# Rows that carry their own weight, a sum made by DMA, and slot lists inverted in batches

## The chip, the cores and the metric

The kernel runs on one core of a Trainium2 chip. The metric is device time in microseconds for one execution, from the first instruction to the last; lower is better. TensorE (PE) does matmuls and transposes, VectorE (DVE) and ScalarE (ACT) the element-wise work, GpSimd (POOL) issues the indirect DMAs (gathers and scatters by a list of rows), SyncE (SP) the plain ones.

## The reference

Four layers run over 6250 nodes of 256 features and 200000 edges, each with a residual: a graph attention layer, a mixture of 8 experts with 2 per token, a graph convolution in both directions, and a mixture of 8 experts with 1 per token and a capacity. What the change touches are the two mixtures and the step between:

```python
# mixture 1: two experts per token, weights from a softmax over the two logits
top_vals, top_idx = jax.lax.top_k(logits, 2);  w = softmax(top_vals)
for e in range(8):
    h = gelu(xn @ W1[e] + b1[e]);  y = y + (h @ W2[e] + b2[e]) * w_full[..., e, None]
x = x + y
# graph convolution: layer norm, two projections, scaled by degree roots
# mixture 2: argmax expert, position in the expert's queue, dropped beyond the capacity
y_tok = ybuf[idx, pos_g] * (prb * kept)[:, None];  x = x + y_tok
```

## The kernel before

Nodes lie in 49 tiles of 128 rows (6272 rows with padding); most stages work in 7 groups of 7 tiles. The residual `x_res` stays on chip through the mixtures.

`project_nodes` normalises a tile, multiplies it with the router and writes the normalised rows to DRAM (`T.xn`, or one half of `T.pair` in the second mixture). In the first mixture SP also fills 12.8 MB of `T.y1` with zeros, in 25 transfers.

`route` picks the experts and gives each choice of each token a slot: a slot is a lane (0 to 127) of one of 112 tiles in the first mixture, 64 in the second. The list "slot to token" is the inverse of "token to slot". It is built by matmuls of one-hots: for each of the 98 (or 49) columns of choices, VectorE writes a float32 one-hot of the lane (128 wide) and one of the tile (112 or 64 wide) that holds the token's number, and TensorE adds their product to `pi` in PSUM (L2344 to L2350, L2394 to L2400). In the second mixture POOL writes a third one-hot with the row's weight (L2373 to L2378), so that the weight of each slot comes out too. From `pi` follow the lists `src_of` (row to gather) and `dst_of` (row to write).

`experts` runs over groups of slots: 56 groups of 256 in the first mixture, 16 of 512 in the second. Each engine runs its own list of steps and meets the others at semaphores. In step (tick) t TensorE does hidden(t-1), turn(t), outs(t-1) and, in the first mixture, a side job that counts edges for the next stage (`DenseTables`): turn transposes the gathered rows `xr`, which has two buffers, hidden and outs are the two matmuls. VectorE copies the turned rows, adds the bias to the product of outs (L2562) and then, in the first mixture, writes two pairs of bf16 one-hots of the side job (L773). SP loads the group's weights as soon as the group two before has left PSUM. POOL's list is one queue in program order: in turn t it issues take(t), the gather of the side job, and put(t-2). take(t) waits until the turn of group t-2 has read the buffer, and, in the second mixture alone, until group t-2 is finished, since there `finish` (L2566) still reads the gathered residual. put(t) scatters the rows of group t after each part of them is ready.

In the first mixture put writes plain rows of `T.y1`. `combine_and_split` (L1642) then loads both rows of each token, ScalarE weights them (`weigh`, L1727), VectorE adds them to `x_res` (`add`, L1786), computes the statistics (L1791), normalises (L1805), TensorE transposes (L1851) and projects (L1863), ScalarE scales the products into `z` (L1746), VectorE adds them to the residual (L1814, L1817), and both cut `z` into three bf16 pieces. ScalarE's order in step s is root(s), piece 0 of s-1, weigh(s+1), piece 1 of s-1, products(s), piece 2 of s-1.

Of the kernel before, what the change touches and what calls it, by code (L numbers as in the profile page):

```python
# [19 lines left out]
P = 128  # L20
# [3 lines left out]
ZCOLS = 1024  # L24
# [252 lines left out]
def project_nodes(k, S, C, tag, x_res, rhs, n_out, out_sb, xn_all=None, affine=None, zeroed=(), xn_rows=None, stored=None, keep=None):  # L277
# [15 lines left out]
    zm = k.sem(f"{tag}_slot_zeros_ready") if zeroed else None  # L293
    zs = k.sem(f"{tag}_slots_zeroed") if zeroed else None
    with ExitStack() as ctx:
        zf = k.sb(ctx, f"{tag}_slot_zeros", [P, ZCOLS]) if zeroed else None
# [14 lines left out]
        @block.sync  # L311
        def _(sp):
            if keep is not None:
                keep.copies(sp)
            if zeroed:
                sp.wait_ge(zm, 1)
                filled = zero_fill(sp, zeroed, zf, zs)
            if xn_all is not None:
                for g in range(S.NT // GROUP):
                    at = slice(g * GROUP, (g + 1) * GROUP)  # L320
                    sp.wait_ge(ev, (g + 1) * GROUP)
                    sp.dma_start(xn_rows.rearrange("(i p) d -> p i d", p=P)[:, at, :], xn_all[:, at, :]).then_inc(xs, 16)
            if zeroed:
                sp.wait_ge(zs, filled)

        @block.gpsimd
        def _(pool):
            if zeroed:
                pool.memset(zf[:, :], 0.0).then_inc(zm, 1)
# [1298 lines left out]
def zero_fill(eng, bufs, zf, sem):  # L1628

    n = 0  # L1630
    for buf in bufs:
        flat = buf.rearrange("(p r) d -> p (r d)", p=P)
        for at in range(0, flat.shape[1], ZCOLS):
            w = min(ZCOLS, flat.shape[1] - at)
            eng.dma_start(flat[:, at:at + w], zf[:, 0:w]).then_inc(sem, 16)
            n += 16
    return n

def combine_and_split(k, S, C, T, weight, rows, x_res, z, zb3):  # L1642
# [11 lines left out]
    gt = k.sems("mid_rows_taken", NG)  # L1654
    wd = k.sem("mid_rows_weighted")
    xa = k.sem("mid_rows_added")
# [12 lines left out]
    xs = k.sem("residual_stored")  # L1669
    with ExitStack() as ctx:  # L1670
        deg = k.sb(ctx, "degree_root", [P, 2, S.NT])
        y = k.sb(ctx, "mid_taken", [P, 2, 2, GROUP, W])
# [9 lines left out]
        po = k.ps(ctx, "mid_products_ps", [P, 2, 512])  # L1682
# [7 lines left out]

        @block.sync
        def _(sp):
            def load(g):
                if g >= 2:
                    sp.wait_ge(xa, 2 * (g - 1))
                for n in range(2):
                    own = rows[n * S.ROWS:(n + 1) * S.ROWS, :].rearrange("(i p) d -> p i d", p=P)
                    sp.dma_start(y[:, g % 2, n, :, :], own[:, at(g), :]).then_inc(gt[g], 16)

            def store(g):  # L1700
                out = slice(g * GROUP * P, (g + 1) * GROUP * P)
                sp.wait_ge(xo, (2 * GROUP + 1) * (g + 1))
                sp.dma_start(T.x[out, :].rearrange("(i p) d -> p i d", p=P), x_res[:, at(g), :]).then_inc(xs, 16)
                sp.wait_ge(pc, 3 * g + 3)
# [3 lines left out]
            for g in range(2):  # L1708
                load(g)
            for g in range(NG):  # L1710
                if g + 2 < NG:
                    load(g + 2)
                if g >= 1:
                    store(g - 1)
            store(NG - 1)
# [5 lines left out]
        def _(act):  # L1721
            def weigh(g):
                act.wait_ge(gt[g], 32)
                for n in range(2):
                    for t in tiles(g):
                        v = y[:, g % 2, n, t % GROUP, :]
                        last = nc.scalar.activation(v, v, ACT.Copy, scale=weight[:, n, t:t + 1])  # L1727
                    last.then_inc(wd, 1)

# [8 lines left out]
            def products(g):  # L1738
                turned(g * GROUP)
                for t in tiles(g):  # L1740
# [3 lines left out]
                    for a in range(2):  # L1744
                        half = slice(a * P, (a + 1) * P)
                        last = nc.scalar.activation(z[:, t, half], po[:, t % 2, half], ACT.Copy, scale=C.dinv[:, a, t:t + 1])  # L1746
# [16 lines left out]
            weigh(0)  # L1763
            act.wait_ge(dv, 1)
            for s in range(NG + 1):
# [12 lines left out]

        @block.vector
        def _(dve):  # L1780
            def add(g):
                for n in range(2):
                    dve.wait_ge(wd, 2 * g + n + 1)
                    if n:
                        dve.wait_ge(xa, 2 * g + n)
                    dve.tensor_tensor(x_res[:, at(g), :], x_res[:, at(g), :], y[:, g % 2, n, :, :], ALU.add).then_inc(xa, 1)  # L1786

            def statistics(g):
                dve.wait_ge(xa, 2 * g + 2)
# [18 lines left out]
            def residual(g):  # L1808
                steps = 2 * GROUP + 1
                dve.wait_ge(ev, (g + 1) * GROUP)  # L1810
                for t in tiles(g):
                    for a in range(2):
                        half = slice(a * P, (a + 1) * P)
# [947 lines left out]
```

## Time and profile before

| what | us |
|---|---|
| median of 3 runs (5192.62 to 5199.15) | 5198.66 |
| the profiled execution | 5202.1 |
| its span, first to last instruction | 5200.3 |
| first routing and its projection (2363 to 2530) | 167 |
| first experts loop (2530 to 3094) | 564 |
| between the loops (3094 to 3294) | 200 |
| second routing and its projection (4585 to 4712) | 127 |
| second experts loop (4712 to the end) | 488 |

The rows below come from one profiled execution. Times are microseconds from the span's start unless marked ns; "idle ... <-" names what ended an engine's wait. PE is TensorE's matmul, PEld its weight load; PEclk is the share of its full clock that was granted.

### The profile page before, as it was taken

The page shows a single profiled execution, that of the slowest core. Times are in us where ns is not written, and L with a number is a line of the kernel's source. Part 1 is how long each engine was busy: PE and PEld are TensorE (multiplying, and loading weights), DVE is VectorE, ACT ScalarE, POOL GpSimd, SP SyncE. Part 2 cuts the span into 40 slices and gives each one's busy share as a digit, 9 for nine tenths or more (in the row PEclk, how much of TensorE's full clock was granted, in tenths as well). Part 3 has the DMA queues.
Part 4 walks back from the last instruction along what each step waited for, and adds up shares of the span by engine and source line. Part 5 has one row for each costly group of instructions (what it writes and reads, how often), then busy time and mean ns, then how long its engine had stood idle before and what let it go on. Part 6 is the DMA issues. An engine that isn't in the chain of part 4 may idle for free. (4 is left out here: it accounts for less than half of the span.)

```text
span 5200.3 us, 88580 instructions
## 1 busy us (share of the span) xinstructions
PE 4158.8 (80%) x27702; PEld 3045.5 (59%) x27703; DVE 3492.6 (67%) x7758; ACT 1649.0 (32%) x2854; POOL 2208.2 (42%) x2243
## 2 busy tenths in 40 slices
PE   3477777777777777765799974699999999958999
PEld 2355555555555555544588863466666666656887
DVE  6366666666666666678655558899998999764444
ACT  1233333333333333313122227333333333231111
POOL 1377777777777777740366640000000000024222
PEclk9678777778787778775899987799999999957999
DMA  4766666666666666644366553365656555463332
GB/s 123 189 167 169 166 170 165 170 165 171 165 171 164 172 163 172 163 116 168 103 203 197 200 177 119 82 95 88 96 86 96 86 94 89 77 197 107 128 127 91
DMA packets 947049, 733.73 MB, mean 141 GB/s; under 512 B 703416, under 2 KB 832243, under 8 KB 944775
## 3 DMA queue, kind: packets, MB, share of 16 engines
q1 hardware_dynamic: 833979, 427.19, 33.3%
q0 software_dynamic: 106192, 296.20, 21.2%
q10 hardware_dynamic: 6652, 7.32, 0.4%
q8 instruction: 143, 2.34, 0.2%
q14 instruction: 83, 0.68, 0.1%
HBM read 485.36 MB, written 92.34 MB: 111 GB/s over the span
## 5 line engine op out<-in xcount | busy, mean ns | idle before, releaser
L1289 POOL DMA_INDIRECT gat_rows<-h_rows,gat_sources x1664 | 1578.0, 948 | 509.3 <-issue 485.3
L1527 PE MATMUL gat_sum_ps<-gat_rows,gat_onehot 128*128 128x265 f32 x3328 | 1169.5, 510 | 2.8 <-DVE gat_rows L1419 2.4
L1527 PEld LDWEIGHTS gat_sum_ps<-gat_rows,gat_onehot 128*128 128x128 f32 x3328 | 793.9, 251 | 189.8 <-issue 4.3
L2056 ACT CAST gnn_z<-build_ps 128x392 bf16<-128x392 f32 x992 | 478.9, 485 | 753.7 <-PE build_ps L2071 753.7
L1998 DVE TENSOR_TENSOR onehot_low<-dense_codes,dense_iota_bf 128x2048 bf16<-128x2048 bf16 x496 | 602.9, 1216 | 2.7 <-PE build_ps L2071 2.7
L2103 PE MATMUL front_ps<-x_res_wide,front_rows 128*128 128x392 bf16 x2976 | 571.9, 329 | 0.0
L2081 PE MATMUL back_ps<-zb_pieces,gnn_z 128*128 128x384 bf16 x3038 | 565.0, 326 | 0.0
L1977 POOL DMA_INDIRECT front_rows<-zf_piece_rows,vrow_nodes x62 | 72.9, 1175 | 1137.8 <-PE front_ps L2103 1127.7
L1419 DVE TENSOR_TENSOR gat_rows<-gat_rows,gat_numerators_ps 128x1024 f32<-128x1024 f32 x416 | 501.9, 1207 | 0.0
L2514 PE MATMUL moe_hidden_ps<-moe_rows_T,moe_w 128*128 128x256 f32 (+1 forms) x1408 | 460.7, 483 | 4.4 <-DMA moe_b<-in_L_ffn_b 2.1
L1365 DVE TENSOR_TENSOR_SCAN gat_running<-gat_flags,gat_turned_ps 128x128 f32<-128x128 f32 x104 | 43.7, 420 | 606.2 <-PE gat_turned_ps L1500 606.2
L2071 PEld LDWEIGHTS build_ps<-onehot_high,onehot_low 128*128 128x128 bf16 x7936 | 349.4, 98 | 167.0 <-issue 37.5
L2524 PE MATMUL moe_out_ps<-moe_w,moe_hidden 128*128 128x256 f32 x1920 | 433.2, 383 | 12.3 <-ACT moe_hidden L2541 11.9
L2514 PEld LDWEIGHTS moe_hidden_ps<-moe_rows_T,moe_w 128*128 128x128 f32 x1408 | 379.2, 323 | 71.5 <-issue 13.1
L1439 DVE TENSOR_TENSOR x_res_wide<-x_res_wide,gat_sum_ps 128x265 f32 x832 | 355.5, 427 | 92.1 <-DVE x_res_wide L1439 86.7
L2071 PE MATMUL build_ps<-onehot_high,onehot_low 128*128 128x49 bf16 x7936 | 369.2, 187 | 43.4 <-DVE onehot_high L1998 42.8
L2524 PEld LDWEIGHTS moe_out_ps<-moe_w,moe_hidden 128*128 128x128 f32 x1920 | 359.5, 190 | 74.2 <-issue 25.2
L2541 ACT ACTIVATE moe_hidden<-moe_hidden_ps,moe_b 128x256 f32<-128x256 f32 (+1 forms) x352 | 194.1, 551 | 566.2 <-PE moe_hidden_ps L2514 566.2
L2081 PEld LDWEIGHTS back_ps<-zb_pieces,gnn_z 128*128 128x128 bf16 x3038 | 264.2, 97 | 143.6 <-issue 1.2
L2103 PEld LDWEIGHTS front_ps<-x_res_wide,front_rows 128*128 128x128 bf16 x2976 | 254.8, 97 | 139.6 <-issue 0.7
L2010 DVE TENSOR_TENSOR gnn_z<-gnn_z,front_ps 128x392 f32<-128x392 f32 x496 | 276.0, 556 | 71.4 <-PE front_ps L2103 70.6
L1307 ACT ACTIVATE gat_numerators_ps<-gat_exponents 128x128 f32<-128x128 f32 x104 | 29.3, 281 | 849.9 <-DVE gat_exponents L1412 629.3
(370 smaller groups left out, 5490.6 us busy)
## 6 DMA issues: line engine op xcount, KB each, us to landing
moe_w<-in_L_ffn_W SPq DMA_DIRECT2D x112, 512.0 KB
gat_targets<-gat_step_targets SPq DMA_DIRECT2D x104, 512.0 KB
moe_w<-in_L_ffn_w SPq DMA_DIRECT2D x32, 1024.0 KB
gat_rows<-h_rows,gat_sources POOLq DMA_INDIRECT x1664
gat_flags<-gat_tile_flags SPq DMA_DIRECT2D x104, 128.0 KB
mid_taken<-moe_rows_out SPq DMA_DIRECT2D x14, 896.0 KB, 7.3
moe_rows_out<-moe_slot_zeros SPq DMA_DIRECT2D x24, 512.0 KB
moe_b<-in_L_ffn_b SPq DMA_DIRECT2D x72, 128.0 KB
```

The lines of the kernel that those rows point to most:

```text
L1289: pool.indirect_dma_start(out=g[:, b, t, :], out_offset=None, in_=T.h[:, :], in_offset=bass.IndirectOffsetOnAxis(ap=idx[:, b, t:t + 1], ax ...
L1419: dve.tensor_tensor(rows[:, :, :, 0:HD], rows[:, :, :, 0:HD], pW[:, n * PART:(n + 1) * PART, :].unsqueeze(3).to_broadcast([P, PART, H, HD] ...
L1439: dve.tensor_tensor(window(w), window(w), po[:, s % BANKS, 0:W], ALU.add).then_inc(ad, 1)
L1527: last = pe.matmul(po[:, s % BANKS, 0:W], o[:, b, s * SUB + t, :], g[:, b, s * SUB + t, :], start=t == 0, stop=t == SUB - 1)
L1998: last = dve.tensor_tensor(out[:, n, :, :, :], ct[:, k % SLOTS, a, at].rearrange("p (u t) -> p u t", t=HITS).unsqueeze(2) .to_broadcast(sh ...
L2010: dve.tensor_tensor(yfT[:, at:at + CN], yfT[:, at:at + CN], pf[:, n, 0:CN], ALU.add).then_inc(ya, 1)
L2056: nc.scalar.copy(AT[:, k % 2, :, CHUNK * c:CHUNK * (c + 1)], pb[:, c % 2, 0:CHUNK * NT].rearrange("p (u h) -> p h u", u=CHUNK)).then_inc(a ...
L2071: last = pe.matmul(pb[:, c % 2, u * NT:(u + 1) * NT], ol[:, n, i, :, t], oj[:, n, i, :, t], start=True, stop=True)
L2081: last = pe.matmul(py[:, k % 2, 0:3 * P], AT[:, (k - 1) % 2, h, :], zb3[:, h, :, :].rearrange("p s f -> p (s f)"), start=h == 0, stop=h == ...
L2103: last = pe.matmul(pf[:, n, 0:CN], zfv[:, first + s, m * P:(m + 1) * P], AV[:, first + s, chunk * CN:(chunk + 1) * CN], start=s == 0 and m ...
L2514: last = pe.matmul(ph[:, f % 2, 0:tok], w1s[:, b, c, f:F:FC], xT[:, b, c, :], start=c == 0, stop=c == 1)
L2524: last = pe.matmul(py[:, q % 2, 0:D], hT[:, f, q * P:(q + 1) * P], w2s[:, b, f, :], start=f == 0, stop=f == FC - 1)
```

## The change

The change has two parts.

The first mixture now hands its sum on by DMA. The router's weight is stored by SP as one more column of the normalised rows (row width 257, or 513 in the second mixture), and these rows exist twice, once per choice, so that a gathered row brings the weight of its own choice. `finish` multiplies by that column in both mixtures. The residual is copied to `T.x`, and put scatters with an accumulating DMA (`compute_op=ALU.add`) into it. Two rows of one token may lie in two groups, so put(t) first waits for the DMAs of put(t-1). take(t) waits for the end of group t-2 in both mixtures. The zero-fill and `T.y1` go. The stage between the loops (`project_and_split`) loads the summed rows straight into `x_res`; `weigh` and `add` go, the products stay in 6 buffers of PSUM, the residual reads them there, the third bf16 piece is written by VectorE's subtraction, and the order of steps is new.

The slot lists are inverted in batches of 14 columns of choices. One-hots are bf16, for 14 columns in one instruction, and the token's number goes in as two bf16 numbers, its lane + 1 and its tile, in two products of the tile's one-hot; TensorE multiplies both at once. The weights' one-hots on POOL go.

```diff
 def take(t):
     if t >= 2:
         pool.wait_ge(tp, 2 * (t - 1))
-        if direct:
-            pool.wait_ge(yd, (t - 1) * Q)
+        pool.wait_ge(yd, (t - 1) * Q)
...
 def put(t):
+    if not guard and t:
+        pool.wait_ge(ys[(t - 1) % 2], 16 * Q * ((t - 1) // 2 + 1))
     for q in range(Q):
         pool.wait_ge(yd, t * Q + q + 1)
...
-            pool.indirect_dma_start(out=y[:, :], out_offset=at, in_=yo[:, t % 2, q, :],
-                                    in_offset=None).then_inc(ys[t % 2], 16)
+            pool.indirect_dma_start(out=y[:, :], out_offset=at, in_=yo[:, t % 2, q, :], in_offset=None,
+                                    bounds_check=S.N - 1, oob_is_err=False,
+                                    compute_op=ALU.add).then_inc(ys[t % 2], 16)
...
 def finish(b, t, q):
     v = yo[:, b, q, :]
+    own = xr[:, b, q, RW - 1:RW]
     dve.wait_ge(yc, t * Q + (q + 1))
-    dve.tensor_scalar(v, v, direct.weight[:, bass.ds(t * Q + q, 1)], None, ALU.mult).then_inc(gs, 1)
+    if not guard:
+        dve.tensor_scalar(v, v, own, None, ALU.mult).then_inc(yd, 1)
+        return
+    dve.tensor_scalar(v, v, own, None, ALU.mult).then_inc(gs, 1)
```

```diff
 # route, VectorE
-for m in range(choices * NT):
-    n, i = m // NT, m % NT
-    if m >= RING:
-        dve.wait_ge(ou, m - RING + 1)
-    ts(ol[:, m % RING, :], C.iota[:, :], lo[:, n, i:i + 1], None, ALU.is_equal)
-    ts(ot[:, m % RING, 0, :], C.iota[:, 0:tiles], hi[:, n, i:i + 1], own[:, n, i:i + 1],
-       ALU.is_equal, ALU.mult).then_inc(oh, 1)
+for r, (a, b) in enumerate(batches):
+    pairs, n = (b - a) // HITS, r % RING
...
+    if r >= RING:
+        dve.wait_ge(ou, batches[r - RING][1])
+    found = of_t[:, n, 0:pairs, :, :]
+    equal(found, 1, tiles).then_inc(of, 1)
+    equal(ol[:, n, 0:pairs, :, :], 0, P)
+    dve.wait_ge(of, r + 1)
+    ts(ot[:, n, 0, 0:pairs, :, :], found, lane[:, 0:1], None, ALU.mult)
+    tt(ot[:, n, 1, 0:pairs, :, :], found, num[:, a:b].rearrange("p (u t) -> p u t", t=HITS).unsqueeze(2)
+       .to_broadcast([P, pairs, tiles, HITS]), ALU.mult).then_inc(oh, 1)
 # route, SP
-sp.wait_ge(stored, 16 * (NT // GROUP))
+sp.wait_ge(wr, 1)
+for n in range(choices):
+    own = tables[n * S.ROWS:(n + 1) * S.ROWS, width - 1:width].rearrange("(i p) d -> p i d", p=P)
+    sp.dma_start(own, weight[:, n, :].unsqueeze(2), allow_slow_non_contiguous=True).then_inc(stored, 16)
+sp.wait_ge(stored, 16 * (choices * (NT // GROUP) + choices))
 # project_and_split, ScalarE (weigh is gone)
 for s in range(NG + 1):
     if s < NG:
-        root(s)
-    if s >= 1:
-        piece(s - 1, 0)
+        products(s)
     if s + 1 < NG:
-        weigh(s + 1)
+        root(s + 1)
     if s >= 1:
         piece(s - 1, 1)
     if s < NG:
-        products(s)
-    if s >= 1:
-        piece(s - 1, 2)
+        piece(s, 0)
 # project_and_split, VectorE (add is gone)
 for s in range(NG + 1):
     if s < NG:
-        add(s)
-        statistics(s)
-    if s >= 1:
-        residual(s - 1)
-    if s < NG:
         normal(s)
     if s >= 1:
         rest(s - 1, 1)
+    if s + 1 < NG:
+        statistics(s + 1)
+    if s < NG:
+        residual(s)
+    if s >= 1:
         rest(s - 1, 2)
```

## Rows read from the trace of the kernel before

**Rows 1.** Stretches: length, busy us (count) of each engine, PEclk, DMA share, GB/s.

```profile
2640.00:3000.00 360.00, 351.19 (x2647) 315.93 (x2646) 199.74 (x339) 85.28 (x188) 230.59 (x189) 1.00 0.61 199
3094.00:3294.00 200.00, 76.80 (x294) 58.33 (x294) 141.70 (x305) 121.81 (x297) 4.22 (x5) 0.65 0.39 124
4740.00:5201.00 461.00, 449.28 (x1636) 360.10 (x1635) 210.76 (x542) 85.18 (x124) 117.44 (x120) 0.99 0.32 113
```

**Rows 2.** Timeline of one tick, first experts loop: start, us, engine, line, instruction.

```profile
2799.96 4.09 PE L2514 MATMUL moe_hidden_ps<-moe_rows_T,moe_w 128*128 128x256 f32 x16
...
2801.98 1.31 POOL L2468 DMA_INDIRECT moe_rows<-normal_rows,moe_slot_source  x1 [0.30 <-issue]
...
2804.69 3.72 PE L2524 MATMUL moe_out_ps<-moe_w,moe_hidden 128*128 128x256 f32 x16 [0.20 <-ACT moe_hidden L2541]
...
2808.44 0.42 DVE L2562 TENSOR_TENSOR moe_out_rows<-moe_out_ps,moe_b 128x256 f32<-128x256 f32 x1 [1.23 <-PE moe_out_ps L2524]
2808.99 1.23 DVE L773 TENSOR_TENSOR count_onehot_lo<-count_lo,count_iota 128x2048 bf16<-128x2048 bf16 x1
...
2809.15 1.92 POOL L2480 DMA_INDIRECT moe_rows_out<-moe_out_rows,moe_slot_target  x1 [0.66 <-DVE moe_out_rows L2562]
...
2810.13 0.56 DVE L773 TENSOR_TENSOR count_onehot_hi<-count_hi,count_iota 128x784 bf16<-128x784 bf16 x1
...
2813.34 0.60 PEld L2504 LDWEIGHTS moe_turn_ps<-ident,moe_rows 128*128 128x128 f32 x4
```

**Rows 3.** Tile view of the output rows, second loop: duration ns min/median/max.

```profile
L2571 DVE TENSOR_SCALAR moe_out_rows<-moe_out_rows,slot_weights x64: 352/353/355, 4750.1 to 5191.5; 128x256 f32<-128x256 f32 x64
```

**Rows 4.** Tile views, 2640 to 3000: gather, its landing; put, its landing.

```profile
L2468 POOL DMA_INDIRECT moe_rows<-normal_rows,moe_slot_source x76: 960/1135/1315, 2639.5 to 2994.6; - x76
...
DMA to landing us min/median/max: 3.4/4.3/4.9
...
L2480 POOL DMA_INDIRECT moe_rows_out<-moe_out_rows,moe_slot_target x75: 997/1001/1928, 2645.3 to 2998.5; - x75
...
DMA to landing us min/median/max: 2.4/2.5/6.9
```

**Rows 5.** Stretches around a wait in the dense stage, columns as in rows 1.

```profile
3915.00:3918.00 3.00, 0.96 (x14) 0.71 (x11) 3.00 (x7) 0.48 (x1) 0.00 (x0) 1.00 0.31 64
3918.00:3921.50 3.50, 3.46 (x25) 2.00 (x26) 3.39 (x7) 0.97 (x2) 0.00 (x0) 0.51 1.15 212
```

**Rows 6.** Timeline of the first routing: weights, first one-hot, lists read.

```profile
2462.80 0.21 DVE L2281 TENSOR_TENSOR gat_bias<-gat_bias,moe_kept 128x49 f32<-128x49 f32 x1
...
2483.11 0.29 DVE L2348 TENSOR_SCALAR moe_onehot_lane<-iota,moe_slot_lane 128x128 f32<-128x128 f32 x1
...
2527.29 0.28 DVE L2354 TENSOR_SCALAR moe_slot_free<-moe_slot_ps 128x112 f32<-128x112 f32 x1 [0.57 <-PE moe_slot_ps L2398]
```

**Rows 7.** Timeline of the second routing: first one-hot, lists read.

```profile
4679.70 0.29 DVE L2348 TENSOR_SCALAR moe_onehot_lane<-iota,moe_slot_lane 128x128 f32<-128x128 f32 x1
...
4710.36 0.22 DVE L2353 COPY slot_weights<-moe_slot_ps 128x64 f32<-128x64 f32 x1 [1.79 <-PE moe_slot_ps L2398]
```

**Rows 8.** DMA issues: out<-in, queue, count, KB each, median us to landing.

```profile
mid_taken<-moe_rows_out SPq DMA_DIRECT2D x14, 896.0 KB, 7.3
...
unit_steps_rows<-unit_steps SPq DMA_DIRECT2D x1, 62.0 KB, 25.4
```

**Rows 9.** Between the loops: one grouped line, then the timeline.

```profile
L1727 ACT ACTIVATE mid_taken<-mid_taken,gat_bias 128x256 f32<-128x256 f32 x98 | 39.8, 498 | 6.1 <-DMA mid_taken<-moe_rows_out 6.1
...
3114.43 1.11 PE L1851 MATMUL mid_xT_ps<-ident,mid_xn 128*128 128x128 f32 x4 [24.64 <-DVE mid_xn L1805]
...
3182.41 1.12 PE L1851 MATMUL mid_xT_ps<-ident,mid_xn 128*128 128x128 f32 x4 [7.13 <-DVE mid_xn L1805]
...
3188.01 0.64 ACT L1736 COPY mid_xT<-mid_xT_ps 128x256 f32<-128x256 f32 x2
...
3199.66 3.76 DVE L1814 SCALAR_TENSOR_TENSOR x_res_wide<-gnn_z,inv_root_degrees,x_res_wide 128x128 f32<-128x128 f32 x14 [2.27 <-ACT gnn_z L1746]
...
3206.09 1.11 PE L1851 MATMUL mid_xT_ps<-ident,mid_xn 128*128 128x128 f32 x4 [7.13 <-DVE mid_xn L1805]
```

More of the change, by code:

```diff
@@ L23 @@
 CH = 16
-ZCOLS = 1024
 SUB = 2
@@ L1624, in _, with project_and_split @@
                                                 op0=ALU.max, op1=ALU.add))
[L1628 to L1642, printed above, removed]
+def project_and_split(k, S, C, T, rows, x_res, z, zb3):
     nc = k.nc
@@ L1774, in _ @@
                 if s < NG:
-                    products(s)
-                if s >= 1:
-                    piece(s - 1, 2)
+                    piece(s, 0)
         @block.vector
         def _(dve):
[L1781 to L1786, printed above, removed]
             def statistics(g):
-                dve.wait_ge(xa, 2 * g + 2)
+                dve.wait_ge(xl[g], 16)
+                dve.nop(nofuse=True)
                 for t in tiles(g):
@@ L1808, in residual @@
             def residual(g):
-                steps = 2 * GROUP + 1
-                dve.wait_ge(ev, (g + 1) * GROUP)
+                steps = GROUP + 1
                 for t in tiles(g):
-                    for a in range(2):
-                        half = slice(a * P, (a + 1) * P)
-                        dve.scalar_tensor_tensor(out=x_res[:, t, half], in0=z[:, t, half], scalar=C.dinv[:, 1 - a, t:t + 1],
-                                                 in1=x_res[:, t, half], op0=ALU.mult, op1=ALU.add).then_inc(xo, 1)
-                dve.wait_ge(xo, steps * g + 2 * GROUP)
+                    dve.wait_ge(ev, t + 1)
+                    dve.wait_ge(nn, t + 1)
+                    dve.scalar_tensor_tensor(out=x_res[:, t, :], in0=product(t), scalar=both[:, t:t + 1],
+                                             in1=x_res[:, t, :], op0=ALU.mult, op1=ALU.add).then_inc(xo, 1)
+                dve.wait_ge(xo, steps * g + GROUP)
                 dve.tensor_tensor(x_res[:, at(g), :], x_res[:, at(g), :],
@@ L1831, in _ @@
             dve.wait_ge(dv, 1)
+            dve.tensor_tensor(both[:, :], C.dinv[:, 0, :], C.dinv[:, 1, :], ALU.mult).then_inc(dv, 1)
+            dve.wait_ge(dv, 2)
+            statistics(0)
             for s in range(NG + 1):
-                if s < NG:
-                    add(s)
-                    statistics(s)
-                if s >= 1:
-                    residual(s - 1)
                 if s < NG:
@@ L2178, in _, with route @@
                 c.mark(pool.tensor_tensor(x, x, back, ALU.add))
-def route(k, S, C, tag, tok, logits, bias, choices, n_exp, capacity, src_of, dst_of, weight, gtab, stored, slot_weight):
+def route(k, S, C, tag, tok, logits, bias, choices, n_exp, capacity, src_of, dst_of, weight, gtab, stored, tables, width):
     nc = k.nc
@@ L2593, in _, with __init__, tables, copies @@
                 side.keep(dve)
+class Accumulated:
+    guard = False
+    def __init__(self, k, S, T, x_res):
+        self.k, self.S, self.T, self.x_res = k, S, T, x_res
+        self.rs = k.sem("residual_rows_kept")
+    def tables(self):
+        S, rows = self.S, self.T.xn
+        return rows, [rows[n * S.ROWS:(n + 1) * S.ROWS, 0:S.D] for n in range(2)]
+    def copies(self, sp):
+        rows = self.T.x.rearrange("(i p) d -> p i d", p=P)
+        for g in range(self.S.NT // GROUP):
+            at = slice(g * GROUP, (g + 1) * GROUP)
+            sp.dma_start(rows[:, at, :], self.x_res[:, at, :]).then_inc(self.rs, 16)
+    def rows_ready(self, pool):
+        pass
+    def out_ready(self, pool):
+        pool.wait_ge(self.rs, 16 * (self.S.NT // GROUP))
 class Direct:
+    guard = True
     def __init__(self, k, S, T, x_res, out):
```

211 lines of the change are left out of this document (97 added, 114 removed).

## The prediction

> **What bounds the kernel now.** I read the table of stretches first [rows 1], which cuts the span into its stages. The edge work (to 2315 us) and the dense products (3294 to 4548) are not touched. In both experts loops the matmuls fill the time: TensorE is busy 351 of 360 us in the first and 449 of 461 in the second, at a granted clock of 1.00 and 0.99. So in the first loop anything that keeps TensorE waiting is added to the time in full. The stage between the loops, 3094 to 3294, has TensorE busy for only 77 of 200 us at a clock of 0.65, and VectorE for 142 and ScalarE for 122: a serial pipeline. The last part of each routing stage is a run of one-hots and matmuls, 44 us and 31 us long [rows 6, 7].
>
> Then I read one turn ("tick") of the first experts loop in order of time [rows 2]. TensorE runs hidden (2799.96, 4.09 us), turn (the transposes of the next group's gathered rows), outs (2804.69, 3.72 us), and some 1.5 us of counts, and begins again; the next turn starts at 2813.34, so a tick is about 9.5 us, and there are 56 groups. The gather on POOL at 2801.98 belongs to the turn at 2813.34: it is issued 11 us ahead, behind the puts of an older group. That lead is what the change touches.
>
> **The change part by part. First, the gather's lead.** A row's weight now travels as the last column of its gathered row, `finish` reads it there, and `take(t)` therefore has a wait for `yd`, the end of `finish` of group t-2, which before only the second loop had. outs of group t-2 runs in the tick just before the one in which turn of group t stands. So each gather can start only when that outs is evicted, and turn stands one hidden phase later. Queued behind the waiting POOL are the second gather, the side gather and the put of group t-2; who waits is TensorE.
>
> Worked on the tick of [rows 2]: the last eviction is 2808.44 + 0.42 = 2808.86. The multiply by the weight comes after it: the same instruction in the second loop takes 0.35 [rows 3], with 0.08 for the semaphore, so 2809.29. POOL starts 0.29 after an eviction (2809.15 against 2808.86), so 2809.58. The first gather's issue takes between 0.96 [rows 4] and 1.92, as the put at 2809.15 did beside VectorE's one-hots of 2808.99 [rows 2]; I take 1.92, since the same one-hots stand there. 0.30 of idle lies between two issues. The second gather lands 4.3 after its issue began, between 3.4 and 4.9 [rows 4]. Sum: 2809.58 + 1.92 + 0.30 + 4.3 = 2816.1 against 2813.34: a stall of 2.8 us. The short end is 2809.58 + 0.96 + 0.30 + 3.4 = 2814.2, a stall of 0.9. The long end takes the put at the same place of the tick, beside the weight loads that SP starts on the last eviction too: 6.9 at most from issue to landing [rows 4], plus 0.5 for the second gather: 2817.0, a stall of 3.7.
>
> The Trainium skill ("SBUF — State Buffer", Who interferes with whom) has it that a `tensor_tensor` on VectorE does not hold up descriptor writing on GpSimd. By that the two issues would take 0.96 each, the stall would be near 1.5 us and the loop some 70 us shorter than below; the trace speaks against it, with 1.92 beside the one-hots [rows 2] and 1.00 in the median of the puts [rows 4].
>
> **Second, the clock.** An idle gap of this size takes TensorE's clock down: in the dense stage a wait that left TensorE 0.96 us of work in 3.0 us was followed by 3.5 us at 0.51, the 1.2 GHz level [rows 5]. The stretch after the gap is turn and outs, which lie on the new chain. 3.5 us at half speed do 1.75 us less work; I take 1.3 per tick, since part of the slow stretch falls beside the wait. Ends: 0 and 3.0 (a slow stretch twice as long).
>
> So a tick grows by 2.8 + 1.3 = 4.1 us; groups 2 to 55 are 54 ticks: +221 us. Ends: 54 x 0.9 = 49 and 54 x 6.7 = 362.
>
> **Third, the put.** It accumulates into `T.x` and waits for the put before it. That wait finds its DMA done: the older put was issued a whole tick earlier and lands in 2.5 to 6.9 us [rows 4]. The trace has no accumulating DMA; bounds from the plain put: 0 (hidden), and 8 us once at the end of the loop for a last put of twice 6.9. I take +2. Its rival is below. The 0.35 us multiply lies in VectorE's slack (200 of 360 us busy [rows 1]).
>
> **Fourth, the routing.** First routing: 98 pairs of float32 one-hots from 2483.11, the lists read at 2527.29: 44.2 us [rows 6]. Now 7 batches. A bf16 one-hot over 2048 elements takes 1.23 us (2808.99) and over 784 it takes 0.56 (2810.13, begun 0.09 before the first's end) [rows 2]; that is 0.53 ns an element and 0.06 from start to start. A batch has 14 x 112 = 1568 elements for the tile (0.89), 14 x 128 = 1792 for the lane (1.00), the product with the lane number and the one with the tile number, over 1568 each. The last is a `tensor_tensor` like the first: 0.89. The trace has no bf16 `tensor_scalar`; half of that and twice that bound it, I take 0.9. Batch 3.7, seven 25.8; the last batch's 14 matmuls of 224 columns at half clock and semaphores add 3.2. Set-up and copies: +0.65 and +0.45, less 0.45 for the dropped `own`; final chain +0.3. New: 30.0, a gain of 14 (8 to 18). Second routing: 30.7 us [rows 7] become 2.6 x 3 + 1.6 + 2.2 = 11.6, with 0.9 of set-up: a gain of 18 (8 to 20).
>
> The weight column is stored by SP as 2 x 6272 and 6272 elements of 4 bytes. Nearest row: 62 KB in 8-byte pieces (7936) took 25.4 us [rows 8]; per piece 3.2 ns, so 40 us and 20 us. The weights are ready at 2463.0 [rows 6]: done by 2504, while the routing ends near 2513; in the second, by 4687 against 4692. Cost 0, covered by the one-hots; if a piece costs twice that, 28 + 15 = 43 us. The Trainium skill ("DMA: Bandwidth & Descriptors", Specifications) names 512 B as the size below which a transfer becomes a read-modify-write; no row here shows a store in 4-byte pieces, and by that rule I would expect the dearer case.
>
> The zero-fill (12.8 MB) goes and the residual copies (6.4 MB) and a second copy of the normalised rows (6.4 MB) come on the same SP queue: the same bytes, spread over a stage of 89 us that VectorE and TensorE fill. 0.
>
> **Fifth, the stage between the loops.** A group takes 23.7 us (transposes at 3182.41 and 3206.09) [rows 9]. 14 weightings (98 in all, 39.8 us [rows 9], so 5.7 a group) leave ScalarE and 2 adds VectorE. New chain of a group: transposes to the last scaled product 11.6 us as before (3188.01 to 3199.66 [rows 9]), the last residual 0.6, bias 2.0, second rest 2.1, root and first normalised tile 0.6, transposes and copy 0.7: 17.6. Gain 6.1 x 6 = 37. Start: the first transposes at 3114.43 [rows 9] waited for two loads, weighting and adding; now one load (7.3 us [rows 8] where two were asked for at once, so that at most), statistics 3.0 and 1.2 more, and ScalarE is free for the copy that stood behind 5.7 us of weighting: gain 12. End: one piece fewer, 2. Together 51 (38 to 62).
>
> **Sum**, against the profiled execution's 5202.1 us (span 5200.3 and 1.8 around it): +221 + 2 - 14 - 18 - 51 = +140, so 5342; the median of the runs is 3.4 below the profiled one: 5338 us.
>
> **The rivals.** *A: the gather lands in time (the other side).* If descriptor issue is not slowed and landing is at its best, the stall is 0.9 us and the clock stays: +49 + 2 - 83 = -32, 5167 us. It decides at a stall and clock loss of 83 / 54 = 1.5 us per tick. For it: the older put no longer stands ahead of the gather in POOL's queue. Against it: 0.9 needs both lowest rows at once, with weight loads in flight.
>
> *B: the accumulating put is slow.* It holds POOL through the wait on the put before it, and take stands behind it. POOL has about 13.6 us a tick; gathers, side gather and puts issue in 7. If an accumulate lands in over 11 us, the put chain sets the tick: 14 us landing and 2.3 of issue make 16.3, a further 54 x 2.7 = 146: 5484 us. Against it: twice the plain put's 2.5 to 6.9 is still 14 at most.
>
> *C: the 4-byte store ends last in the routing:* +43, 5381 us.
>
> *D: the change doesn't do what it says:* the one-hots stay bound as now, since the element-wise products replace what they save: -32 of gain lost, 5370 us; it lies inside the range.
>
> **How the numbers follow.** Main case 0.62, A 0.12, B 0.10, C 0.09, D 0.07. The main case by its ends: 5199 + 49 - 100 = 5148 and 5199 + 362 + 8 - 54 = 5515; both need all ends together, so I cut to 5190 to 5480, which leaves out most of A and the dearer half of B. 0.2% (10 us) is about what a measurement of this kernel tells from no change. Faster by more: A and a sliver of the main case, 0.13; same 0.04; slower 0.83.
>
> **What would show it.** In the first loop: TensorE's turn waits for the gather's DMA in 54 ticks by about 2.8 us; POOL's first gather waits for VectorE; the tick is near 13.6 us and the clock alternates. If the turn waits for nothing, A; if POOL's put waits for a DMA, B. In the routing the list reads should follow the first one-hot by 29 and 12 us; SP's landing after them is C. Between the loops the transposes should be 17.6 us apart. The forecast is wrong in sign if the stall and the clock cost together less than 1.5 us per tick.

## The result and the profile after

The changed kernel takes 5405.5 us (median, 5396.7 to 5410.0) against 5195.4 (5192.6 to 5199.2) for the kernel before, measured side by side: a ratio of 1.0402, 95% interval 1.0390 to 1.0413. It is slower, as forecast; the time is 67 us above the forecast 5338. The profiled execution took 5399.4 us, with a span of 5397.6; the forecast for a profiled execution was 5342, so 57 us have to be found. The other 10 are spread between executions: the profiled one before lies 7 us above the median of 5195.4, where the forecast reckoned with 3, and the profiled one after lies 6 us below its own.

I cut both spans at the same instructions and subtracted. Each mark is the start of one instruction in the timeline, as in [rows 6, 7, 9].

| stretch (first to last mark) | before, us | after, us | difference | forecast |
|---|---|---|---|---|
| first routing, to the first gather | 78.7 | 60.5 | -18.2 | -14 |
| first experts loop, first turn to the copy of the in-degrees | 549.9 | 788.2 | +238.3 | +223 |
| between the loops, degree roots to the start of the dense stage | 189.7 | 136.3 | -53.4 | -51 |
| second projection, first statistics to the routing's first step | 73.6 | 106.1 | +32.5 | 0 |
| second routing, to the first gather | 55.4 | 53.7 | -1.7 | -18 |

The other stretches differ by 1.0 us or less each. The last two rows hold the miss: 30.8 us lost where the forecast had 18 won, 49 of the 57 us.

The table of stretches of the kernel after (columns as in [rows 1]), with the one stretch of the kernel before that [rows 1] does not have:

```profile
2640.00:3000.00 360.00, 282.11 (x1772) 246.50 (x1771) 149.36 (x280) 58.38 (x129) 171.89 (x130) 0.86 0.51 135
3312.00:3455.00 143.00, 76.85 (x294) 58.26 (x294) 103.53 (x242) 71.66 (x185) 1.35 (x2) 0.74 0.38 125
4752.00:4810.00 58.00, 49.13 (x226) 44.29 (x226) 37.45 (x146) 31.39 (x117) 0.00 (x0) 0.50 1.06 122
4810.00:4830.00 20.00, 14.09 (x68) 13.59 (x68) 3.00 (x8) 10.24 (x39) 0.00 (x0) 0.50 1.04 323
4830.00:4858.00 28.00, 0.00 (x0) 0.00 (x0) 0.00 (x0) 0.00 (x0) 0.00 (x0) 0.50 1.09 126
4881.00:4910.00 29.00, 5.92 (x50) 5.00 (x50) 10.12 (x24) 0.00 (x0) 0.00 (x0) 0.50 1.19 3
```

The second projection of the kernel before, same view:

```profile
4585.00:4643.00 58.00, 49.15 (x226) 44.29 (x226) 37.29 (x147) 31.62 (x118) 0.00 (x0) 0.50 0.93 301
```

In the first loop TensorE is busy 282 of 360 us where it was 351 [rows 1], and its granted clock is 0.86 where it was 1.00. Between the loops the same matmul time now fits into 143 us instead of 200. In the second projection the engines do the same work in the same 58 us, but the DMA engines, all busy, move 122 GB/s instead of 301. So there are 28 us left at the end (4830 to 4858) in which no engine does anything and the DMAs still run at 126 GB/s: SP is still at its last issue of normalised rows, and the routing's first step starts as that ends:

```profile
4849.22 8.45 SPq L316 DMA_DIRECT2D normal_and_residual_rows<-moe_xn_all  x1
...
4858.11 0.57 DVE L2222 TENSOR_TENSOR moe_logits<-moe_raw_logits,b_gate 128x392 f32<-128x392 f32 x1 [41.54 <-PEq L292]
```

One tick of the first loop after, from the timeline (columns as in [rows 2]):

```profile
2801.46 0.65 PE L2481 MATMUL moe_turn_ps<-ident,moe_rows 128*128 128x128 f32 x4 [2.91 <-DMA moe_rows<-normal_rows,moe_slot_source]
...
2801.95 5.30 PE L2501 MATMUL moe_out_ps<-moe_w,moe_hidden 128*128 128x256 f32 x16
...
2807.29 0.42 DVE L2539 TENSOR_TENSOR moe_out_rows<-moe_out_ps,moe_b 128x256 f32<-128x256 f32 x1 [1.23 <-PE moe_out_ps L2501]
2807.75 0.35 DVE L2549 TENSOR_SCALAR moe_out_rows<-moe_out_rows,moe_rows 128x256 f32<-128x256 f32 x1
2808.02 1.22 DVE L760 TENSOR_TENSOR count_onehot_lo<-count_lo,count_iota 128x2048 bf16<-128x2048 bf16 x1
...
2808.91 1.22 POOL L2442 DMA_INDIRECT moe_rows<-normal_rows,moe_slot_source  x1 [6.17 <-DVE moe_out_rows L2549]
...
2810.43 1.27 POOL L2442 DMA_INDIRECT moe_rows<-normal_rows,moe_slot_source  x1 [0.30 <-issue]
...
2813.26 1.63 POOL L2457 DMA_INDIRECT residual_rows<-moe_out_rows,moe_slot_target  x1 [0.30 <-issue]
...
2815.19 0.65 PE L2481 MATMUL moe_turn_ps<-ident,moe_rows 128*128 128x128 f32 x4 [2.89 <-DMA moe_rows<-normal_rows,moe_slot_source]
```

This is the chain that the prediction drew: outs, eviction, multiply, gather on POOL, landing, turn. The turn waits 2.9 us for the gather's DMA, outs takes 5.30 us where it took 3.72 [rows 2], and two turns are 13.7 us apart where it was 9.5 (in the stretch of 360 us, 26 turns: 13.85 on the mean). The put behind the gathers has no wait for a DMA in front of it, only 0.30 us of issue.

The totals of that wait between 2640 and 3000, from the tile view of the gathered rows: what POOL's gather waited for, and who waited for the gather (us, times):

```profile
  DVE moe_out_rows L2549: 153.1, 25
...
  PE moe_turn_ps L2481: 77.3, 26
```

The two routings and the first steps between the loops, from the timeline; they answer to [rows 6, 7, 9]:

```profile
2485.54 1.08 DVE L2323 TENSOR_TENSOR moe_onehot_lane<-moe_slot_codes,moe_iota_bf 128x1792 bf16<-128x1792 bf16 x1
...
2509.57 0.27 DVE L2335 TENSOR_SCALAR moe_slot_free<-moe_slot_ps 128x112 f32<-128x112 f32 x1 [1.66 <-PE moe_slot_ps L2373]
...
3325.12 1.12 PE L1811 MATMUL mid_xT_ps<-ident,mid_xn 128*128 128x128 f32 x4 [14.44 <-DVE mid_xn L1759]
...
3390.18 1.12 PE L1811 MATMUL mid_xT_ps<-ident,mid_xn 128*128 128x128 f32 x4 [5.86 <-DVE mid_xn L1759]
...
3407.16 1.11 PE L1811 MATMUL mid_xT_ps<-ident,mid_xn 128*128 128x128 f32 x4 [5.86 <-DVE mid_xn L1759]
...
4867.03 0.36 SPq L2352 DMA_DIRECT2D normal_and_residual_rows<-gat_bias  x1
...
4880.97 1.08 DVE L2323 TENSOR_TENSOR moe_onehot_lane<-moe_slot_codes,moe_iota_bf 128x1792 bf16<-128x1792 bf16 x1
...
4890.48 0.23 DVE L2335 TENSOR_SCALAR moe_slot_free<-moe_slot_ps 128x64 f32<-128x64 f32 x1 [1.13 <-PE moe_slot_ps L2373]
...
4911.79 0.97 POOL L2442 DMA_INDIRECT moe_rows<-normal_and_residual_rows,moe_slot_source  x1 [161.32 <-POOLq L2171]
```

The lists follow the first lane one-hot by 24.0 us (44.2 before) and 9.5 us (30.7 before). But in the second routing they are read at 4890.5 and the gather starts at 4911.8, 21.3 us later, where it was 3.2. In between SP waits for the weight column that it issued at 4867.03:

```profile
SPq L2171 <- DMA normal_and_residual_rows<-gat_bias: 43.3, 1, 43.3
```

By the trace's records of single DMA packets the normalised rows ahead of it on the queue end at 4884.4, and the last of its 6272 pieces of 4 bytes at 4909.6.

The rows of the second table, whose pitch went from 512 to 513 floats (2048 to 2052 bytes), in the tile view of the kernel after; SP's issues of the residual copies and of the normalised rows (duration ns min/median/max):

```profile
L2621 SPq DMA_DIRECT2D normal_and_residual_rows<-x_res_wide x7: 360/3213/9247, 4751.9 to 4772.2; - x7
L316 SPq DMA_DIRECT2D normal_and_residual_rows<-moe_xn_all x7: 1286/4219/8445, 4823.3 to 4849.2; - x7
```

The same two in the kernel before:

```profile
L2613 SPq DMA_DIRECT2D normal_and_residual_rows<-x_res_wide x7: 360/1938/3246, 4584.6 to 4594.6; - x7
L322 SPq DMA_DIRECT2D normal_and_residual_rows<-moe_xn_all x7: 359/462/3788, 4618.0 to 4657.4; - x7
```

An issue of SP lasts longer now: 3.2 and 4.2 us in the median, where it was 1.9 and 0.46. The time of one 1024-byte piece comes out of a stretch's row: 16 DMA engines times their share, divided by the pieces moved per unit of time (a share above 1 means that pieces overlap on an engine). Before: 0.93 x 16 / (301 GB/s / 1024 B) = 51 ns. After: 1.06 x 16 / (122 / 1024) = 142 ns. From 4810 to 4830 the same queue stores to the output, whose rows lie 1024 bytes apart: 1.04 x 16 / (323 / 1024) = 53 ns. So of these 1024-byte pieces only those that go into the 2052-byte rows are slow.

### The profile page after: what moved, and what is told of

The parts are those of the page before. It is cut to its first block and busy times, and to the rows that moved or that the text cites. A ratio compares the mean times of both kernels' runs of the same rounds, so it can differ in the third digit from the quotient of the medians.

```text
span 5397.6 us, 88098 instructions
## 1 busy us (share of the span) xinstructions
PE 4192.6 (78%) x27556; PEld 3069.2 (57%) x27557; DVE 3458.4 (64%) x7566; ACT 1600.3 (30%) x2742; POOL 2206.9 (41%) x2193
## 5 line engine op out<-in xcount | busy, mean ns | idle before, releaser
L2501 PE MATMUL moe_out_ps<-moe_w,moe_hidden 128*128 128x256 f32 x1920 | 504.3, 427 | 1.5 <-ACT moe_hidden L2518 1.3
L2501 PEld LDWEIGHTS moe_out_ps<-moe_w,moe_hidden 128*128 128x128 f32 x1920 | 416.9, 221 | 73.9 <-ACT moe_hidden L2518 2.7
L2442 POOL DMA_INDIRECT moe_rows<-normal_rows,moe_slot_source x112 | 138.1, 1233 | 555.3 <-DVE moe_out_rows L2549 333.3
```

Source lines behind the costliest of these rows:

```text
L2501: last = pe.matmul(py[:, q % 2, 0:D], hT[:, f, q * P:(q + 1) * P], w2s[:, b, f, :], start=f == 0, stop=f == FC - 1)
```

## The experiments

My theory at this point had two parts, with nothing in common: the gather's lost lead makes the whole loss of the first loop, and the stores into rows 2052 bytes apart make the whole loss of the second projection and routing. The rivals: the accumulating put, or the 1028-byte rows, lengthen the loop; and the number of stores on SP's queue, not their pitch, makes them slow.

**Undo the wait, keep the rest.** In the first mixture VectorE copies a group's two weights out of the gathered rows as soon as they have been turned; `take` waits for that copy. The second mixture keeps its wait; that branch and the new tile's declaration are left out below.

```diff
-                    pool.wait_ge(yd, (t - 1) * Q)
+                    pool.wait_ge(wk, t - 1)
...
@@ VectorE, after the copies of the turned rows
+                    dve.wait_ge(yd, (t - 1) * Q)
+                dve.tensor_copy(wt[:, b, :], xr[:, b, :, RW - 1]).then_inc(wk, 1)
...
@@ finish
-                    dve.tensor_scalar(v, v, own, None, ALU.mult).then_inc(yd, 1)
+                    dve.wait_ge(wk, t + 1)
+                    dve.tensor_scalar(v, v, wt[:, b, q:q + 1], None, ALU.mult).then_inc(yd, 1)
```

> The changed kernel, but in the first experts loop VectorE copies the two weights of a group out of the gathered rows into a small tile right after the turned rows, and the gather of a later group waits for that copy instead of for the multiply at the end of the group. Theory (the gather's lost lead, stall and clock, is the whole loss of the loop): a tick goes back to about 9.5 us, the loop from 788 to about 550 us, the time to 5405 - 238 = 5167 us (5150 to 5190). Rival (the accumulating put, the wait of each put on the one before, or the 1028-byte rows make the loop long): the tick stays over 11 us, the time over 5280 us.

Measured: 5179.7 us, ratio to the kernel before 0.9964 (0.9950 to 0.9978). The loop takes 549.1 us. Its stretch in the first loop, and the second projection:

```profile
2640.00:3000.00 360.00, 351.07 (x2649) 315.39 (x2649) 223.26 (x452) 85.07 (x188) 244.44 (x189) 1.00 0.71 197
4510.00:4568.00 58.00, 49.24 (x227) 44.39 (x227) 37.12 (x146) 31.86 (x118) 0.00 (x0) 0.50 1.06 110
```

The first row is the kernel before again: 351 us of matmuls, clock 1.00, with the accumulating puts, their waits and the 1028-byte rows all in place. The 238 us were the wait, and its rivals cost nothing on the path: a put does wait for the DMAs of the one before, 9 times and 16.3 us in all in these 360 us, but TensorE is busy as long as before. The time is 13 us above the 5167 that I expected because the second projection and the gap ahead of the second gather got longer still (117.4 and 28.4 us, against 106.1 and 21.3); the slow stores vary from one program to the next, even with the table's pitch unchanged.

**The wait alone, in the kernel before.**

```diff
                 if t >= 2:
                     pool.wait_ge(tp, 2 * (t - 1))
-                    if direct:
-                        pool.wait_ge(yd, (t - 1) * Q)
+                    pool.wait_ge(yd, (t - 1) * Q)
```

> The kernel before with one edit: the gather of group t waits, as in the changed kernel, for the end of group t - 2 (here its last eviction, as there is no multiply in this loop). Nothing is accumulated and the rows have 1024 bytes. Theory: the wait alone makes the loop long; a tick grows from 9.5 to about 13.5 us (0.35 less than with the multiply), the time to 5195 + 54 x 4.0 = 5411 us (5390 to 5435). Rival (the wait needs the accumulating put in front of it to hurt): under 5300 us.

Measured: 5455.6 us, ratio 1.0492 (1.0474 to 1.0509). The loop takes 804.4 us, 254.5 more than without the wait. The stretch in the loop:

```profile
2640.00:3000.00 360.00, 282.02 (x1789) 247.05 (x1788) 132.29 (x230) 56.66 (x125) 140.66 (x125) 0.86 0.40 132
```

This is the changed kernel's row almost to the digit, in a kernel that accumulates nothing. So the wait is enough by itself. It costs 254.5 us here and 238.3 in the changed kernel, though there a multiply of 0.35 us lies on the chain as well. I did not pursue these 16 us: the run with the other pitch (below) has the changed kernel's first loop unaltered, and takes 801.2 us for it where the changed kernel takes 788.2, so such a stalled loop moves by 13 us between programs.

**What of it is the clock.** Eight unused matmuls on TensorE in the gap:

```diff
             def turn(i, b, t, first):
+                if not guard:
+                    for _ in range(8):
+                        pe.matmul(px[:, 1, tok:tok + P], C.ident[:, :], C.ident[:, :], start=True, stop=True)
                 pe.wait_ge(xl[b], i * (16 * Q) + 16 * Q)
```

Measured: 5338.4 us, ratio 1.0266 (1.0249 to 1.0283). The loop's stretch, then TensorE in one tick of it:

```profile
2640.00:3000.00 360.00, 319.78 (x2490) 295.57 (x2490) 168.18 (x318) 65.68 (x145) 192.71 (x145) 1.00 0.59 152
```

```profile
2783.78 1.95 PE L2478 MATMUL moe_turn_ps<-ident 128*128 128x128 f32 x16
2786.94 0.65 PE L2484 MATMUL moe_turn_ps<-ident,moe_rows 128*128 128x128 f32 x4 [1.21 <-DMA moe_rows<-normal_rows,moe_slot_source]
2787.43 3.62 PE L2504 MATMUL moe_out_ps<-moe_w,moe_hidden 128*128 128x256 f32 x16
...
2796.21 1.95 PE L2478 MATMUL moe_turn_ps<-ident 128*128 128x128 f32 x16
```

The granted clock is back at 1.00, outs takes 3.62 us, and there are 29 turns in the 360 us, a tick of 12.4. From the first gather to the copy of the in-degrees it takes 720.1 us, the changed kernel 797.1: 77.0 less, or 1.4 us per tick of 54, give or take the spread of 13 us named above. More work on the engine made the kernel faster; what its rows show in return is the clock. What stays of the 238.3, 161 us or 3.0 per tick, is the stall. The whole time fell by less, 67 us, as the second projection and the gap ahead of the second gather were slow again (117.2 and 30.0 us, 19.8 more than in the changed kernel).

**The pitch of the second table.** Rows of 528 floats (2112 bytes); the weight is written 16 times, as one piece of 64 bytes. The diff is cut to the lines that set the pitch and the store.

```diff
-        T.pair = k.dram("normal_and_residual_rows", [S.ROWS, 2 * D + 1])
+        T.pair = k.dram("normal_and_residual_rows", [S.ROWS, 2 * D + 16])
...
@@ route, SP, with pad = 16
-                own = tables[n * S.ROWS:(n + 1) * S.ROWS, width - 1:width]
-                sp.dma_start(own, weight[:, n, :].unsqueeze(2), allow_slow_non_contiguous=True)
+                own = tables[n * S.ROWS:(n + 1) * S.ROWS, width - pad:width]
+                sp.dma_start(own, ww[:, n, :, :], allow_slow_non_contiguous=True)
```

> The changed kernel, but the rows of the second mixture's table have a pitch of 528 floats (2112 bytes) instead of 513 (2052 bytes); the weight is stored 16 times in a row, as one piece of 64 bytes. The first mixture is untouched. Theory (the pitch is what slows the stores): 1024-byte stores go from 137 to 159 ns a piece back to about 50, the second projection from 106 to about 75 us, the gather follows the lists in 3 us instead of 21: 5405 - 50 = 5355 us (5343 to 5368). Rival (the stores are slow because three sets of rows and the weights stand on one queue): nothing moves, 5405 us.

Measured: 5360.7 us, ratio 1.0314 (1.0297 to 1.0331). The second projection takes 73.5 us and the gather follows the lists by 3.2 us, both as before. The stores are as many as in the changed kernel, on the same queue; the rival falls. For the rows, which are stored ahead of the weights, this shows the pitch as the cause; the weights' pieces grew from 4 to 64 bytes in the same edit, so for the 18.1 us that the gather lost the two are not told apart. The first loop, unaltered, took 13.0 us longer than in the changed kernel (801.2 us); without that the two terms, 32.6 and 18.1 us, would have come out in full.

**Both edits.**

> Both edits together: the early copy of the weights and the pitch of 2112 bytes. Theory (two separate causes): 5405 - 238 - 50 = 5117 us (5100 to 5140), faster than the kernel before by some 1.5 per cent. Rival (one cause hides in the other, or the routing gains are not real): 5170 us or more.

Measured: 5108.1 us (5107.5 to 5109.8), ratio 0.9827 (0.9811 to 0.9844): faster than both kernels. Its stretches, loop and second projection:

```profile
2640.00:3000.00 360.00, 351.07 (x2649) 315.39 (x2648) 224.27 (x452) 85.25 (x188) 245.71 (x189) 1.00 0.71 197
4511.00:4569.00 58.00, 49.15 (x226) 44.30 (x226) 37.32 (x147) 31.58 (x117) 0.00 (x0) 0.50 0.93 301
```

Both rows are those of the kernel before. What is left is the change's own gain, about 90 us.

**Which pitches are slow.** The kernel with both edits, with other pitches (the runs with 2052 bytes keep 4-byte weights). The GB/s, the share and the time per piece go by the first stretch of the second projection, in which only the table's residual rows are stored: it ends before their 6.4 MB are through. (Over a fixed 58 us the faster programs already store to the output, whose pieces take about 50 ns and hide part of a difference.) The last column is the mean of the weight pieces in the packet records.

| pitch of the second table, bytes | stretch: GB/s, DMA share | ns per 1024-byte piece | second projection, us | weight piece |
|---|---|---|---|---|
| 2048 (kernel before) | 4586:4603: 340, 1.03 | 50 | 73.6 | none |
| 2052 (changed kernel) | 4753:4803: 123, 1.09 | 145 | 106.1 | 4 B, 104 ns |
| 2052, early copy | 4511:4567: 106, 1.07 | 165 | 117.4 | 4 B, 116 ns |
| 2052, table moved | 4516:4553: 164, 1.08 | 108 | 81.9 | 4 B, 62 ns |
| 2056 | 4510:4529: 306, 1.09 | 58 | 73.5 | 8 B, 15 ns |
| 2060 | 4512:4536: 250, 1.11 | 73 | 73.7 | 12 B, 24 ns |
| 2064 | 4511:4528: 333, 1.06 | 52 | 73.7 | 16 B, 19 ns |
| 2068 | 4511:4532: 276, 1.09 | 65 | 73.5 | 20 B, 23 ns |
| 2112 | 4512:4529: 338, 1.03 | 50 | 73.7 | 64 B, 11 ns |
| 2560 | 4511:4528: 339, 1.03 | 50 | 73.7 | 512 B, 28 ns |

The runs with 2056 and 2068 bytes also changed the first table (1032 and 1044 bytes a row), so that the second lies elsewhere in memory.

> The kernel with both edits, with a pitch of the second table of 516 floats (2064 bytes, a multiple of 16) and the weight in pieces of 16 bytes. If a row's start has to lie on a multiple of 64 bytes: 1024-byte stores stay near 140 ns, the second projection near 106 to 117 us, 5150 to 5175 us. If it is only the odd 4 bytes that hurt: 50 ns, 74 us, 5108 us.

Measured: 5106.0 us in one run, 52 ns a piece. A multiple of 16 bytes is enough; 64 are not needed.

> The kernel with both edits, with a pitch of 640 floats (2560 bytes, a multiple of 512) and the weight in pieces of 512 bytes. If 64 bytes are enough for full speed, the 2112 bytes of the run with both edits are as good: 5108 us, with 1024-byte stores at about 50 ns in both. If pieces have to lie on 512 bytes, this run alone is at 50 ns and the other was in between: up to 10 us less in the second projection. The gather reads a quarter more bytes, which the second loop should hide.

Measured: 5114.1 us in one run. 512 bytes are no better than 64. The routing is 6 us longer, since the weights are first copied 128 times each.

> The kernel with both edits, with pitches of 514 floats (2056 bytes) in the second table and 258 (1032 bytes) in the first, weights in pieces of 8 bytes. If multiples of 16 bytes are needed: 1024-byte stores of the second projection at 110 to 160 ns, 5150 to 5175 us. If only an odd number of 4-byte words hurts: 50 ns, 5108 us. The first table, as before, about 53 ns either way.

Measured: 5105.4 us in one run. The pieces take 58 ns, a little more than with a multiple of 16, but the projection hides it: for the time a multiple of 16 is not needed either.

> The kernel with both edits, with pitches of 517 floats (2068 bytes) in the second table and 261 (1044 bytes) in the first, weights in pieces of 20 bytes. If rows that start off a multiple of 16 bytes are slow wherever they leave a gap: both tables slow, 1024-byte stores above 100 ns in the second and, now that its rows have a gap of 20 bytes, in the first projection too, 5170 us or more. If the 2052 bytes are a case of their own: both near 50 ns, 5108 us. If only the first table is spared for its shorter rows: second slow, first at 53 ns, 5150 to 5175 us.

Measured: 5108.0 us in one run; 65 ns in the second table, 52 in the first (2385 to 2420), whose rows now have a gap of 20 bytes. An odd number of words does not by itself cost time. The pieces are slower than with a multiple of 16, but 2052 bytes, at 108 and more, are a case of their own in size.

> The early copy, the second table with the 2052 bytes of the changed kernel, and the first table with 1088 bytes a row, which moves where the second lies in memory by 12544 x 60 = 752,640 bytes. If the pitch of 2052 bytes itself is slow: 1024-byte stores of the second projection at 110 to 175 ns, 106 to 117 us for it, 5160 to 5185 us. If it was the place of the table in memory: about 50 ns, 74 us, 5110 us.

Measured: 5135.6 us in one run:

```profile
4516.00:4553.00 37.00, 31.02 (x142) 27.77 (x142) 24.59 (x99) 19.33 (x72) 0.00 (x0) 0.50 1.08 164
```

Between the two answers: still slow, 108 ns instead of 145 to 165, with 8.3 us lost in the projection and 16.8 ahead of the gather. At both places of the table the pitch makes the stores slow. How slow depends on something else. The place of the table may be a part of it, which is not shown; it is not all, since the three programs that kept the first table as it was gave 106.1, 117.4 and 117.2 us.

> The kernel with both edits, with a pitch of 515 floats (2060 bytes) in the second table and weights in pieces of 12 bytes; the first table stays at 1028 bytes. If 2052 bytes are a case of their own: about 50 ns, 5107 us. If pitches just above 2048 bytes grow slower towards 2052: between 55 and 150 ns and 5110 to 5160 us.

Measured: 5107.6 us in one run:

```profile
4512.00:4536.00 24.00, 18.74 (x87) 17.11 (x88) 15.68 (x63) 12.15 (x45) 0.00 (x0) 0.50 1.11 250
```

73 ns, by the row, is half as much again as with 2048 bytes, but the projection hides it. So all four pitches that are no multiple of 16 bytes have slower pieces (58, 65, 73, and 108 to 165 ns, against 50 to 52), though they do not grow evenly towards 2052; and among the pitches tried only 2052 costs time on the path. Why is open: I have no run that separates it further. The packet records say only that few pieces are to blame: between 4752 and 4810 in the changed kernel the median piece takes 46 ns, as fast as any, while one in twenty takes over 467 and one in a hundred over 2465 (65 and 81 ns in the kernel before).

**The first table.**

> The kernel with both edits, and the first table too with a pitch on a multiple of 64 bytes: 272 floats (1088 bytes) instead of 257, its weights in pieces of 64 bytes. The first projection stores at 53 ns a piece already and its 4-byte weights were done before the one-hots: theory, nothing on the path moves, 5108 us (5100 to 5116). Rival (the misaligned rows of the first table cost something in the stores or in the gather): 5 to 15 us less.

Measured: 5108.5 us (5107.9 to 5110.8), ratio 0.9824 (0.9808 to 0.9841): the same as with both edits. The 1028-byte rows cost nothing that shows in the time. (Their pieces took 54 ns in the changed kernel and 60 with both edits, from 2388 to 2422; with 1088 bytes 50.)

## Why the prediction was right in sign and where it missed

*The gather's lead* was right in mechanism and nearly in size, by errors that cancel. From the eviction's end to the turn I had 7.24 us (2808.86 to 2816.1); the tick above has 2807.71 to 2815.19, 7.48. The multiply took 0.39 (I had 0.43). POOL began 0.81 us after it, where I had 0.29. The first gather and its idle took 1.52, where I had 2.22. The landing took 4.76, where I had 4.3. The turn then waited 2.9 us (I had 2.8); by the run with the busy gap the stall costs 3.0 per tick.

The issue of 1.92 us was the worst term. The gathers take 1.22 and 1.27 us beside the one-hots. The Trainium skill ("SBUF — State Buffer", Who interferes with whom) has it that a `tensor_tensor` on VectorE does not hold up descriptor writing on GpSimd; the trace is nearer to that than to my figure. The stall of 1.5 us that I worked out from it does not follow from my own terms: with 0.96 for the issue they give 2809.58 + 0.96 + 0.30 + 4.3 - 2813.34 = 1.8, and a loop 52 us shorter, not 70. Nor did 1.8 come, because the semaphore and the landing took more.

*The clock*: forecast 1.3 us per tick (0 to 3.0), measured 1.4 in the run that fills the gap. Together 238.3 / 54 = 4.4 per tick against 4.1, +17 us in the sum.

*The put*: +2 forecast, nothing found. The accumulating DMA lands in a median of 3.8 us in the changed kernel and its issue takes 1.6 us instead of 1.0; the early-copy run shows that neither ends last. In the changed kernel the put finds the DMAs of the one before done, as I had it; in the early-copy run, with its shorter tick, the accumulate lands in a median of 6.0 us and some puts do wait. Rival B falls, and so does A: the gather never lands in time.

*The routing* holds the step that failed. The one-hots went better than forecast: a batch takes 3.31 us (2485.54 to the next one's 2488.85), not 3.7, as the product with the lane number takes 0.62 and not the 0.9 I took. The lists come 20.2 and 21.2 us sooner after the first lane one-hot, with 1.7 and 1.4 us more ahead of it (the first tile one-hot among them). Rival D falls. In the first routing the 4-byte store behaved: 12544 pieces at 28 ns, ended by 2480, far ahead of the lists.

The failed sentence is "in the second, by 4687 against 4692. Cost 0". In the second routing the 4-byte pieces took 104 ns and ended 19 us behind the lists, which is rival C (priced at 43 for both routings, 15 of it in the second; +18.1 in the second alone). These are times on one DMA engine: if all 16 share the work, my 3.2 ns per piece is 51 on one (an estimate), so the first routing's pieces took about half of that and the second's twice, which was C's condition. They also stood behind the slow normalised rows. And its premise was wrong by a step I did not write at all: I priced the weight column as an extra store, and "the same bytes" as 0, but did not ask what one more float does to the 1024-byte stores that were there already. They went from 50 to 145 ns a piece and cost 32.5 us in the second projection, ahead of the routing. In its place the runs show the 2052-byte pitch as the cause of the 32.5 us: with 2056 to 2560 bytes the loss vanishes. The 18.1 us vanish in the same runs, but there the weights' pieces are larger too; that the pitch slows the 4-byte pieces as well is argued from the 28 ns that such pieces took in the first table. The Trainium skill ("DMA: Bandwidth & Descriptors", Specifications) names 512 B as the size below which a transfer becomes a read-modify-write; here pieces of 8 to 64 bytes into the second table took 11 to 24 ns, and 4-byte pieces 28 into the first table and 62 to 116 into the second, so the dearer case came in one of the two routings only, and the size alone does not tell the price.

*Between the loops*: -53.4 against -51. A group takes 17.0 us (3390.18 to 3407.16) where I had 17.6, and the start won 10.1 us (degree roots to first transposes, 18.4 to 8.3) where I had 12.

The range was set by the ends of the loop; that it had room for the 49 us of the second mixture, which no term of it but C's stood for, is luck.

The sum then: +17 in the loop, -2 for the put, -4 in the first routing, -2 between the loops, +49 in the second mixture, which makes the 57 us up to rounding.

## What to carry to other kernels

A value that rides in a gathered row keeps the row's buffer alive until its last reader; copy it out early, or the next gather waits for the end of the work (238 us here for two floats per lane and group). In a chain that TensorE fills, price a stall twice: the gap itself, and the slow clock behind it (3.0 and 1.4 us per tick). When a row grows by a column, look at the time per piece of every store into that table, and not at the bytes alone: it is one division in the table of stretches.

## What I had not expected of the hardware

1024-byte stores into rows 2052 bytes apart took 108 to 165 ns a piece while only such rows were stored, against 50 to 52 with pitches of 2048, 2064, 2112 and 2560 bytes, and 58 to 73 with 2056, 2060 and 2068. In the first table they took 54 to 60 with 1028 bytes, 52 with 1032 and 1044, and 50 with 1088. At 2052 most pieces are as fast as ever; one in a hundred takes over 2.4 us.

Eight useless matmuls per tick, 2 us of work, made the changed kernel 67 us faster (5405.5 to 5338.4), by keeping the granted clock at 1.00 where it had been 0.86.
